# A mixture-of-experts kernel: expert 0 behind three index groups, expert weights held on chip

### What is the reference?

```python
z1 = einsum('bfi,bir->bfr', x, v[:, 0]) / 128            # v = u = fside, rank 16
z  = einsum('bfr,bor->bfo', z1, u[:, 0]) / 16
h  = gelu(einsum('bfi,oi->bfo', x, W) + fc_bias + z + cond, exact)     # (16, 128, 128)
h2 = h.reshape(-1, 128)
scores = sigmoid(h2 @ gate_w.T)                          # (2048, 16)
topk_score, topk_ids = top_k(scores.T, 256)              # for each expert, 256 tokens
xin = h2[topk_ids]
up = einsum('ecd,efd->ecf', xin, up_w) + up_b[:, None]   # f = 512
g  = einsum('ecd,efd->ecf', xin, gw) + gb[:, None]
eo = einsum('ecf,edf->ecd', silu(g) * up, down_w) + down_b[:, None]
out = zeros_like(h2).at[topk_ids.reshape(-1)].add((eo * topk_score[..., None]).reshape(-1, 128))
shared = einsum('bsf,df->bsd', silu(h @ sh_gate_w.T) * (h @ sh_up_w.T), sh_down_w)
return x + out.reshape(16, 128, 128) + shared
```

### What was edited?

- Nine sets of expert weights have buffers of their own and are loaded early, during the bisection. Five more go into tiles that are dead by then (`weff`, `hrow`, `hT`, `xT_sb`, `first`), and the last two into the buffers of experts 0 and 1. Every expert's load has its own semaphore.
- Expert 0 starts once groups 0 to 2 are numbered. Group 3 (experts 4 to 7) is numbered inside expert 0, groups 4 and 5 inside experts 1 and 2. The grid of group 1 uses another PSUM bank than that of group 0.
- The shared branch ends among groups 0 and 1, with its last parts in another order. The warming matmuls are 8 and 6 in place of 6 and 10.
- The row copies of one group of blocks move from VectorE to ScalarE; VectorE makes half of expert 0's lower weights in steps 1 and 7 of the bisection. The first load of ScalarE's queue is another one.

```diff
 OUT_STEPS = [2, 3, 4, 5, 7, 8, 9, 10, 11, 12, 13, 14]
-ROWS_STEPS = [1, 1, 2, 3, 10, 11]
-ROWS_ORDER = [2, 1, 3]
-UPPER_STEP = 6
-SLOTS = B - len(OUT_STEPS)
+ROWS_STEPS = [1, 1, 2, 3, 4, 5, 10, 11]
+ROWS_ORDER = [2, 1, 0, 3]
+UPPER_STEP, LOWER_STEPS = 6, [1, 7]
 GATE_AT = P - E
...
 AHEAD = 5
-ROWS_N, Y_N, GU_N, WD_N = 8, 4, 4, 4
+ROWS_N, Y_N, OWN = 8, 4, 9
...
         db_sb = sb("db_sb", [P, E, P])
-        wgu_sb = [sb(f"wgu{i}", [P, G_N]) for i in range(GU_N)]
-        wd_sb = [sb(f"wd{i}", [P, FC, P]) for i in range(WD_N)]
+        wgu_own = [sb(f"wgu{i}", [P, G_N]) for i in range(OWN)]
+        wd_own = [sb(f"wd{i}", [P, FC, P]) for i in range(OWN)]
...
+        flat = [t[:].rearrange("p b c -> p (b c)") for t in (weff, hrow)] + [hT[:]] + [
+            t[:].rearrange("p b c -> p (b c)") for t in (xT_sb, first)]
+        wgu_sb = [t[:] for t in wgu_own] + [t[:, 0:G_N] for t in flat] + [wgu_own[e][:] for e in range(2)]
+        wd_sb = [t[:] for t in wd_own] + [t[:, G_N:G_N + F].rearrange("p (f o) -> p f o", o=P) for t in flat] + [
+            wd_own[e][:] for e in range(2)]
         low_banks = ctx.enter_context(nc.psum_tensor("low_banks", [P, 4, 512], F32))
...
         ld_sh, ld_db = sem("ld_sh"), sem("ld_db")
-        ld_wgu = [sem(f"ld_wgu{i}") for i in range(4)]
-        ld_wd = [sem(f"ld_wd{i}") for i in range(WD_N)]
+        ld_wgu = [sem(f"ld_wgu{i}") for i in range(E)]
+        ld_wd = [sem(f"ld_wd{i}") for i in range(E)]
         bias_ready, lowrank_ready, weff_ready = sem("bias_ready"), sem("lowrank_ready"), sem("weff_ready")
         y_ready, h_ready, hrow_T = sem("y_ready"), sem("h_ready"), sem("hrow_T")
-        hrow_ready, hrow_first = sem("hrow_ready"), sem("hrow_first")
+        hrow_ready = sem("hrow_ready")
         logits_ready, score_ready, scoreT, hscore_ready = (
...
+        def index_bank(n):
+            return bank[5] if n == 1 else bank[0]
         def low_at(g):
...
                 finish(OUT_STEPS.index(n))
-        def shared_slot(n, finish, start):
-            if len(OUT_STEPS) + n < B:
-                finish(len(OUT_STEPS) + n)
-            if len(IN_STEPS) + n < B:
-                start(len(IN_STEPS) + n)
...
             sp.dma_start(sh_sb[:], shw).then_inc(ld_sh, 16)
+            def load_weights(e):
+                sp.dma_start(wgu_sb[e], wgu[e]).then_inc(ld_wgu[e], 16)
+                sp.dma_start(wd_sb[e], wd[e]).then_inc(ld_wd[e], 16)
             for e in range(2):
-                sp.dma_start(wgu_sb[e][:], wgu[e]).then_inc(ld_wgu[e], 16)
-                sp.dma_start(wd_sb[e][:], wd[e]).then_inc(ld_wd[e], 16)
-            for e in range(2, 4):
-                sp.dma_start(wgu_sb[e][:], wgu[e]).then_inc(ld_wgu[e], 16)
+                load_weights(e)
             sp.dma_start(db_sb[:], down_b.partition_broadcast(P)).then_inc(ld_db, 16)
-            sp.wait_ge(hrow_first, 1)
-            sp.wait_ge(hrow_ready, 3)
+            for e in range(2, OWN):
+                load_weights(e)
+            sp.wait_ge(y_ready, B)
+            load_weights(OWN)
+            sp.wait_ge(hrow_ready, 4)
             sp.wait_ge(hscore_ready, 1)
...
             orows = out.rearrange("b p c -> p b c")
+            sp.wait_ge(first_ready, 8)
+            sp.dma_start(orows[:, 0:8, :], first[:, 0:8, :]).then_inc(first_done[0], 16)
             for n in range(2):
-                sp.wait_ge(first_ready, 8 * n + 8)
-                sp.dma_start(orows[:, 8 * n:8 * n + 8, :], first[:, 8 * n:8 * n + 8, :]).then_inc(first_done[n], 16)
-            for e in range(2, E):
-                if e >= GU_N:
-                    sp.wait_ge(act_ready, (e - GU_N + 1) * FC)
-                    sp.dma_start(wgu_sb[e % GU_N][:], wgu[e]).then_inc(ld_wgu[e % GU_N], 16)
-                if e >= WD_N:
-                    sp.wait_ge(down_ready, e - WD_N + 1)
-                sp.dma_start(wd_sb[e % WD_N][:], wd[e]).then_inc(ld_wd[e % WD_N], 16)
+                sp.wait_ge(table_done[n], 16)
+            load_weights(OWN + 1)
+            sp.wait_ge(first_ready, B)
+            sp.dma_start(orows[:, 8:16, :], first[:, 8:16, :]).then_inc(first_done[1], 16)
+            for e in range(OWN + 2, OWN + 4):
+                load_weights(e)
+            for n in range(2):
+                sp.wait_ge(first_done[n], 16)
+            load_weights(OWN + 4)
+            for e in range(OWN + 5, E):
+                sp.wait_ge(act_ready, (e - OWN - 4) * FC)
+                sp.wait_ge(down_ready, e - OWN - 4)
+                load_weights(e)
...
             logits(1)
-            h_rows(0)
+            h_rows(ROWS_ORDER[0])
...
             tr.then_inc(scoreT, 1)
-            h_rows(ROWS_ORDER[0])
+            h_rows(ROWS_ORDER[1])
...
                 if n < 2:
-                    h_rows(ROWS_ORDER[n + 1])
+                    h_rows(ROWS_ORDER[n + 2])
...
             shared_out(len(OUT_STEPS) - 1, [SC - 1])
-            slot_n = iter(range(SLOTS))
-            def shared_next():
-                shared_slot(next(slot_n), shared_out, shared_in)
+            shared_in(13)
...
             pe.matmul(bank[0][:, 8:10], ones, rank_cnt[:, 0:2], start=False, stop=True).then_inc(offs_ready, 1)
-            shared_next()
-            pe.wait_ge(hrow_ready, 3)
+            shared_out(12)
+            pe.wait_ge(hrow_ready, 4)
             pe.wait_ge(slot_ready, 1)
...
             mm.then_inc(slotT, 1)
-            keep_warm(6, bank[6])
+            shared_in(14)
+            shared_out(13)
+            shared_in(15)
...
                 pe.wait_ge(numbered_ready, n + 1)
-                if n:
-                    pe.wait_ge(idx_ready, n)
+                if n > 1:
+                    pe.wait_ge(idx_ready, n if n > 2 else 1)
                 size = GROUPS[n][1]
...
                     at = slice(b * V * size, (b + 1) * V * size)
-                    mm = pe.matmul(bank[0][0:V * size, 0:V * size], high_is[n % 2][:, at], numbered[n % 2][:, at],
+                    mm = pe.matmul(index_bank(n)[0:V * size, 0:V * size], high_is[n % 2][:, at], numbered[n % 2][:, at],
                                    start=(b == 0), stop=(b == B - 1))
...
                 for e in range(size):
-                    mm = pe.matmul(bank[0][:, 256 + CT * e:256 + CT * (e + 1)],
+                    mm = pe.matmul(index_bank(n)[:, 256 + CT * e:256 + CT * (e + 1)],
                                    spread[0:V * size, e].rearrange("k h v -> k (h v)"), tile_at[size][:],
...
             columns(0)
+            shared_out(14)
             grid(1)
+            shared_out(15)
             columns(1)
-            shared_next()
+            keep_warm(8)
             grid(2)
-            shared_next()
             columns(2)
-            grid(3)
-            shared_next()
-            columns(3)
             pe.wait_ge(first_ready, B)
-            keep_warm(10, bank[7])
+            keep_warm(6)
             transpose_rows(0)
...
                 gate_up(e)
-                if e in (1, 2):
+                if e < 3:
                     grid(e + 3)
...
                 down(e)
-                if e in (1, 2):
+                if e < 3:
                     columns(e + 3)
...
         def _(act):
+            act.dma_start(cf_sb[:, 0:C_FIRST], cf[:, 0:C_FIRST]).then_inc(ld_wt, 16)
             for n in range(2, 4):
                 load_fs(act, n)
-            act.dma_start(cf_sb[:, 0:C_FIRST], cf[:, 0:C_FIRST]).then_inc(ld_wt, 16)
...
-                act.wait_ge(hrow_T, 2 + ROWS_ORDER.index(g))
+                act.wait_ge(hrow_T, 1 + ROWS_ORDER.index(g))
                 return act.activation(hrow[:, 4 * g + blocks.start:4 * g + blocks.stop, 0:P],
...
                 upper_weights(1, n)
-            for n in range(SLOTS):
-                shared_slot(n, shared_y, shared_read)
+            shared_read(13)
+            shared_y(12)
+            shared_read(14)
+            shared_y(13)
+            shared_read(15)
+            shared_y(14)
+            shared_y(15)
...
-            def copy_rows(n):
-                dve.wait_ge(hrow_T, 1)
-                part = dve.tensor_copy(hrow[:, 2 * n:2 * n + 2, 0:P],
-                                       rows_bank[0][:, 2 * n * P:2 * (n + 1) * P].rearrange("p (b o) -> p b o", o=P))
-                if n:
-                    part.then_inc(hrow_first, 1)
             def shared_mul(t):
...
                     link(dve.tensor_scalar(place4[:], place[:], 4.0, None, ALU.mult))
-                if n < 2:
-                    copy_rows(n)
+                if n in LOWER_STEPS:
+                    m = LOWER_STEPS.index(n)
+                    dve.wait_ge(w_hi_ready, 1)
+                    part = dve.tensor_tensor(w_lo[0][:, m * CAP:(m + 1) * CAP], wgu_sb[0][:, m * CAP:(m + 1) * CAP],
+                                             w_hi[0][:, m * CAP:(m + 1) * CAP], ALU.subtract)
+                    if m:
+                        part.then_inc(w_lo_ready, 1)
                 if n - 2 in IN_STEPS:
...
```

(41 more changed lines are left out.)

### What does the profiler show before the change?

The page is one execution under the profiler, slowest core; times in us unless marked ns, Lnnn a source line. Parts: engine busy times, 40 slices in busy tenths (PEclk is TensorE's granted clock), DMA queues, the critical chain, the costliest instruction groups (busy, mean ns, idle before and its releaser), DMA issues.

```text
span 190.0 us, 3351 instructions
## 1 busy us (share of the span) xinstructions
PE 144.8 (76%) x1170; PEld 130.2 (69%) x1172; DVE 112.5 (59%) x329; ACT 93.2 (49%) x252; POOL 85.3 (45%) x68
## 2 busy tenths in 40 slices
PE   8498796997659387999999999575980399859700
PEld 3386686996548345989999898575980399859600
DVE  0245898999873651899778867472571047652400
ACT  3269865675201002757677766563570246653400
POOL 0000000000026660077777788388845888783660
PEclk9879999999987958999999999998897569996965
DMA  3999000029002154346978787676575343323321
GB/s 65 342 412 395 10 3 0 3 78 281 2 3 58 35 150 137 98 109 189 209 199 208 208 166 187 157 146 146 107 195 134 45 73 57 43 46 28 28 16 11
DMA packets 16176, 22.71 MB, mean 120 GB/s; under 512 B 1824, under 2 KB 10784, under 8 KB 16032
## 3 DMA queue, kind: packets, MB, share of 16 engines
q1 hardware_dynamic: 10224, 17.90, 29.1%
q0 software_dynamic: 5632, 4.46, 17.1%
q10 hardware_dynamic: 304, 0.14, 0.3%
HBM read 18.17 MB, written 4.33 MB: 118 GB/s over the span
## 4 chain that ended last, share of the span: by engine, by line
PE 26%; issue 21%; POOL 19%; DVE 19%; ACT 5%; DMA 4%; POOLq 1%; ACTq 1%; DVEq 0%
POOL out L640 14%; PE low_banks L460 6%; POOL rows L630 6%; DVE hits L740 4%; PE high_banks L448 4%; PE high_banks L450 3%; PE high_banks L449 3%; DVE sh_act L715 3%; DMA cf_sb<-in_cf 2%; PE high_banks L279 2%; PE low_banks L301 2%; DVE high_is L800 2%; DVE low_is L802 2%; DVE cand L757 1%; DMA rows<-h_and_scores,idx 1%
## 5 line engine op out<-in xcount | busy, mean ns | idle before, releaser
L640 POOL DMA_INDIRECT out<-y,idx x32 | 51.0, 1592 | 32.4 <-ACT y L606 13.6
L630 POOL DMA_INDIRECT rows<-h_and_scores,idx x32 | 34.2, 1068 | 66.4 <-DVE idx L823 57.9
L448 PE MATMUL high_banks<-x_hi,w_hi 128*128 128x256 f32 x128 | 38.6, 301 | 1.0 <-DVE x_lo L839 1.0
L832 DVE SCALAR_TENSOR_TENSOR act<-high_banks,wgu,silu 128x256 f32<-128x256 f32 x64 | 29.5, 481 | 16.3 <-ACT silu L593 15.3
L449 PE MATMUL high_banks<-x_lo,w_hi 128*128 128x256 f32 x128 | 36.9, 288 | 0.0
L450 PE MATMUL high_banks<-x_hi,w_lo 128*128 128x256 f32 x128 | 36.7, 287 | 0.0
L460 PE MATMUL low_banks<-wd,act 128*128 128x128 f32 x256 | 34.8, 294 | 0.0
L593 ACT ACTIVATE silu<-high_banks,wgu 128x256 f32<-128x256 f32 x64 | 29.0, 468 | 9.9 <-PE high_banks L450 8.1
L460 PEld LDWEIGHTS low_banks<-wd,act 128*128 128x128 f32 x256 | 33.3, 210 | 0.0
L448 PEld LDWEIGHTS high_banks<-x_hi,w_hi 128*128 128x128 f32 x128 | 25.5, 199 | 1.4 <-DVE x_lo L839 1.4
L449 PEld LDWEIGHTS high_banks<-x_lo,w_hi 128*128 128x128 f32 x128 | 25.4, 198 | 0.0
(11 more groups left out here) (114 smaller groups left out, 195.4 us busy)
## 6 DMA issues: line engine op xcount, KB each, us to landing
wgu<-in_wgu SPq DMA_DIRECT2D x16, 516.0 KB, 4.0
wd<-in_wd SPq DMA_DIRECT2D x16, 256.0 KB, 4.0
h_and_scores<-hrow SPq DMA_DIRECT2D x2, 576.0 KB, 4.3
xT_sb<-in_xT SPq DMA_DIRECT2D x4, 256.0 KB, 5.1
db_sb<-in_down_b SPq DMA_DIRECT2D x1, 1024.0 KB, 11.8
out<-first SPq DMA_DIRECT2D x2, 512.0 KB, 4.8
rows<-h_and_scores,idx POOLq DMA_INDIRECT x32, 2.8
out<-y,idx POOLq DMA_INDIRECT x32, 3.4
```

Source lines behind the costliest of these rows:

```text
L448: pe.matmul(to, w_hi[p][:, w], x_hi[p][:], start=True, stop=False)
L630: pool.indirect_dma_start(rows[e % ROWS_N][:, c, :], None, table, bass.IndirectOffsetOnAxis(ap=idx[:, e, c:c + 1], axis=0)).then_inc(gathe ...
L640: pool.indirect_dma_start(out.rearrange("b p c -> (b p) c"), bass.IndirectOffsetOnAxis(ap=idx[:, e, c:c + 1], axis=0), y_sb[e % Y_N][:, c, ...
L832: dve.scalar_tensor_tensor(act_sb[e % 2][:, f, :], bank[4 + f][:, CAP:2 * CAP], wgu_sb[e % GU_N][:, G_UB + f:G_UB + f + 1], silu[:, f, :], ...
```

### What were the times without the change?

| | before |
|---|---|
| time, median (lowest, highest) | 192.97 us (188.24, 193.37) |
| profiled execution: time, span | 191.79 us, 190.0 us |
| busy: PE, DVE, ACT, POOL | 144.8, 112.5, 93.2, 85.3 us |
| DMA, 107 to 133 us | 0.73 of the time busy, 177 GB/s |
| DMA, 133 to 160 us | 0.51, 107 GB/s |
| DMA, 160 to 190 us | 0.26, 28 GB/s |
| granted TensorE clock, 58 to 72 us; 72 to 81 us | 0.74; 0.94 |
| chain that ended last: PE, issue, POOL, DVE | 26%, 21%, 19%, 19% |

### What was predicted before the run?

The prediction took TensorE and VectorE to bound the kernel until expert 0 starts, then GpSimd, which issues every gather and scatter. 193.0 - 7 (head) - 6 (loop) = 180, stated as 179 us, range 172 to 186.

### Faster or slower?

Faster: a run takes 6.4% less time than it did.

The changed kernel takes 179.43 us (median of ten runs, 176.4 to 183.94) against 190.74 us before (ten runs, 188.24 to 193.37). The ratio is 0.9364, with a 95% interval of 0.9286 to 0.9443: faster by 6.4%. That ratio leaves out the slower executions of both kernels, of the changed one six of ten (179.11 us and more), and the medians of all runs give 0.941. The profiled execution took 179.42 us, its span is 177.6 us. The forecast was 179 us.

The account below looks back on a forecast made before the run.

Parts of the forecast that it names:

- the sum: Whole kernel: 193.0 - 7 - 6 = 180 us, stated as 179 us in case typical runs lie nearer the earlier lowest time.
- the head: Up to the first scatter: expert 0's transposes about 9.5 us earlier, less 2.7 us for expert 4's gathers, gives about 7 us.
- The 2.7 us: Ahead of expert 0's transposes: six warming matmuls estimated as 6/9 of 4.05 us, after group 2's indices at 60 us.
- the 8.9 us forecast: Expert 0: the first scatter came 8.9 us behind the transposes before the change, at 81.11 us.
- the 1.07 us each that were forecast: Ahead of the first scatter: expert 4's two gathers, 2 x (1.07 + 0.30) = 2.7 us.
- The loop: GpSimd from the first scatter on: 90 us of work took 103 us; shorter waits should save about 6 us.
- The two waits from which the forecast was made: In the loop: waits of 2.92 and 4.04 us for scatters to land, expected to shrink to half a microsecond each.
- The tail: End of the kernel: some 4 us of waiting for TensorE's last expert, expected to stay.
- The way to the other side: Late loads delay first gathers and shared-output store, scatters stay late, table stored 4 us later: 197 us; slower given 0.03.

### Why was the prediction right?

The main cause of the 6.4% has two parts of about equal size. Expert 0 reaches GpSimd's first scatter about 6 us earlier, and the GpSimd loop that follows, which sets the end, is 6.6 us shorter because almost no weights are loaded in it. The mechanism is the one that was forecast. That 179 us met 179.4 so closely is partly luck: the sum subtracted 13 us from 193.0, the median of three runs, where ten runs gave 190.7, and the gain was 11.3 us.

- **What bounds the kernel.** The prediction said that TensorE and VectorE set the head, and GpSimd everything after the first scatter. That held. When the first scatter was moved ahead of two gathers, it began 2.3 us earlier, counted from the start of the bisection, and the loop, with these two gathers in it, grew by 2.8 us: only what GpSimd has to issue and wait for counts.
- **The head, forecast 7 us.** The first scatter moved from 81.11 to 75.30 us, 5.8 us. The transposes of expert 0 were forecast near 63 us and came at 63.05. That was luck, as two terms of the sum missed and offset each other: group 2's indices came at 61.84 and not at 60 us, and the six warming matmuls took 1.5 and not 2.7 us, since they ran at a granted clock of 1.00 and the first of them started before the indices were written. (The 2.7 us were scaled from nine matmuls before; the kernel issues ten there, of which the trace has nine.) Expert 0's result was ready at 71.79 us, 8.7 us behind the transposes, close to the 8.9 us forecast. The two gathers of expert 4 ahead of the first scatter took 2.35 and 0.94 us of issue, 1.2 us more than the 1.07 us each that were forecast; 0.4 us of that lay ahead of the result, so the first scatter came 3.5 us behind the result where 2.7 us were forecast. Counted from the start of the bisection, which began 0.6 us later than before in this execution, the first scatter is 6.4 us earlier.
- **The start, left out of the forecast.** VectorE's first tile of the projection's weights began at 5.04 us instead of 7.10, as the small load it needs is now first in its queue, but the projection then ran slower (3.54 us for its last 16 matmuls, against 2.21). In the three other kernels with the new order of the start, whose last 16 matmuls took 2.21 us as before, the bisection began at 15.50 to 16.08 us, 0.8 to 1.4 us earlier than before. What that load is worth was not tried by itself.
- **Why the head gains.** The new order does it, not the weights: counted from the bisection, the first scatter came at 58.2 us with the new order alone and at 64.1 us with the held weights alone, against 64.3 before and 57.8 with both. Starting expert 0 behind three index groups instead of four is a large part of it. With group 3 put back ahead of expert 0 the kernel took 183.0 us, against 179.4, and the first scatter came 4.4 us later. My theory for that run was that only 0.6 us would be lost, as the early start is eaten by expert 4's gathers. It left out TensorE's clock. During group 3's numbering TensorE was busy for 1.29 of 4 us and its granted clock fell to 0.50 (1.2 GHz). The warming matmuls took 0.47 us each instead of 0.25, and gate and up of expert 0 ran from 69.13 to 73.78 us, 4.65 us, against 3.14 us. The Trainium skill, in "TensorE: Matmul & The Clock Gate", section "What's actually happening", says that the array is throttled by default and that activity releases it. The trace agrees: 0.50 behind the idle stretch, 1.00 in the changed kernel, where TensorE was busy for 2.93 of the same 4 us. The kernel before also had group 3 ahead and a clock of 0.50, but it spent that on its longer row of warming matmuls (4.05 us) and then did expert 0's gate and up in 3.14 us. So the 4.4 us belong to group 3 with only six warming matmuls; what group 3 costs ahead of expert 0 with ten was not run.
- **The loop, forecast 6 us.** It took 96.75 us instead of 103.31, 6.6 us less. The two waits from which the forecast was made shrank from 2.92 to 0.72 and from 4.04 to 0.82 us, 5.4 us together, close to the half microsecond each that was forecast; the other 1.2 us are smaller waits. The cause is the weight traffic: with the new order but weights in four rotating buffers the loop took 104.3 us, with waits of 3.89 and 3.64 us, and the whole kernel 186.3 us; with the old order and held weights the loop took 97.4 us. With rotating weights a scatter took up to 6.9 us (old order) and 6.5 us (new order) from issue to landing; in the four kernels with held weights it took 4.5 us at most. The four long waits in the middle of the loop (2.92, 4.04, 3.89 and 3.64 us) all stand where a 516 KB load was issued between 0.4 us before and 1.2 us behind the start of a scatter, in a turn with only one gather to fill the time. In the other turns with one gather, in all six traces, the wait was 0.3 to 1.9 us; the 1.9 us came without any load beside it, and what caused it is open. The Trainium skill, in "DMA: Bandwidth & Descriptors", section "Issuing engines are not separate DMA queues", says that transfers from the different queues end on the same 16 DMA engines and interleave. The traces agree: the longest landing was 6.9 us before, against a median of 3.4 us, and 3.7 us in the changed kernel.

The queue of loads (SPq) and GpSimd in the kernel before, around its two long waits:

```profile
115.70 0.33 SPq L266 DMA_DIRECT2D wgu<-in_wgu  x1
...
138.09 0.33 SPq L266 DMA_DIRECT2D wgu<-in_wgu  x1
```

```profile
116.12 1.57 POOL L640 DMA_INDIRECT out<-y,idx  x1 [0.30 <-issue]
118.00 1.25 POOL L630 DMA_INDIRECT rows<-h_and_scores,idx  x1 [0.30 <-issue]
122.17 1.57 POOL L640 DMA_INDIRECT out<-y,idx  x1 [2.92 <-DMA out<-y,idx]
...
136.88 1.57 POOL L640 DMA_INDIRECT out<-y,idx  x1 [0.31 <-issue]
138.76 1.30 POOL L630 DMA_INDIRECT rows<-h_and_scores,idx  x1 [0.30 <-issue]
144.09 1.57 POOL L640 DMA_INDIRECT out<-y,idx  x1 [4.04 <-DMA out<-y,idx]
```

- **The tail** was forecast to stay at some 4 us, as a wait for TensorE's last expert. Its size stayed: the waits ahead of the last two pairs of scatters were 2.92 and 1.87 us before, 2.28 and 2.01 us after. The reason given held only in part. Before, the first of them ended with the result of expert 14 and the second with the landing of a scatter; in the changed kernel both ended with a landing.
- **Do the parts add up?** From the bisection's start to the end of GpSimd's last scatter the new order alone saves 5.1 us (167.6 to 162.5), the held weights alone 6.1 us (161.5), and both 13.0 us (154.6). So 1.8 us come only with both, nearly all in the loop, which is 1.0 us longer than before with the new order alone; it isn't settled whether that is an interplay or the scatter between executions, since each kernel has one trace. In medians the parts are 4.7 and 3.9 us, and the whole 11.3 us.
- **The way to the other side** asked for the late loads to spoil the first gathers and the store of the shared output. They run at that time (400 GB/s from 64 to 68 us), but the gathers of expert 0 were already issued, and the table was stored at 41.2 us (40.6 before). One gather of expert 4 took 2.35 us to issue; it took as long with the weights rotating, so holding them isn't the reason.

### What carries over to other kernels?

Where one engine issues small indirect transfers and waits for each to land, bulk loads on another queue can lengthen it, as they did here, even if their own consumers don't wait; move them to a stretch without such a chain, into tiles that are already dead. Look at the turns with the least work to hide the landing: two of sixteen held 5.4 of the 6.6 us here. And when the head of a pipeline is reordered, count where TensorE stands idle right before its first large stage, as the clock that it then gets is part of the price: with group 3 put back ahead of expert 0 it was 1.5 us in that expert's gate and up alone.

### What did the runs show of the hardware?

- The start of the kernel varies with the pace of TensorE. The last 16 projection matmuls took 2.21 us in four of the six traces, 3.54 us in the changed kernel's and 3.74 us in that of the old order with held weights, and the bisection began between 15.50 and 19.12 us. The three kernels with the earliest starts have the changed one's code up to the bisection but for the weight loads, and two of them these loads too, so neither the weight loads nor the order explains the slow ones. The cause is open.
- The granted clock in the records doesn't always match the pace of the matmuls. In the old order with held weights it is 1.00 from 7 to 16 us, while eight projection matmuls took 2.08 us, as long as in the changed kernel from 9 to 11 us, where 0.50 is recorded.

These are the windows of the kernel with the old order and held weights, and then those of the changed kernel (stretch and its length; busy us and instructions of PE, PEld, which is TensorE's loading of weights, DVE, ACT and POOL; granted clock, DMA share, GB/s):

```profile
7.00:10.00 3.00, 2.25 (x12) 2.03 (x16) 1.29 (x3) 1.23 (x4) 0.00 (x0) 1.00 1.05 383
10.00:13.00 3.00, 3.00 (x24) 2.55 (x24) 0.69 (x1) 1.70 (x5) 0.00 (x0) 1.00 1.04 419
```

```profile
7.00:10.00 3.00, 2.85 (x20) 2.48 (x21) 0.69 (x1) 1.30 (x5) 0.00 (x0) 0.68 1.03 368
10.00:13.00 3.00, 3.00 (x20) 2.55 (x19) 1.07 (x3) 1.68 (x5) 0.00 (x0) 0.50 1.01 408
```
